# A decoder layer in one launch: spreads built later, three projections begun on the high part, three idle matmuls, orders re-planned

## The chip, the cores and the metric

The kernel runs on the 8 cores of one Trainium2 chip. Every core has its own four of the 32 batches and all the weights; the cores do not talk to each other. The metric is the device time of the slowest core in microseconds.

## What is computed

The input x is 32 batches of 128 tokens by 256 channels, with a context of the same size. Three blocks, each behind a layernorm and added to x:

```
x = x + attn(layernorm(x))           # 16 heads; softmax over the QUERY axis, then only
                                     # Out[e,a,x] = sum_b A[e,a,b] * V[e,a,x]: a weight per token and head times v
x = x + xattn(layernorm(x), ctx)     # 16 heads, keys and values from ctx, |i - j| <= 64 kept, softmax over keys
x = x + experts(layernorm(x))        # router softmax over 8 experts, the best 2, each a 256x256 matrix;
                                     # out = sum over the two of (expert_out + prob) * weight
```

## The kernel before, in words

A core's four batches are two groups (g = 0, 1) of two. Everything is float32; five weights, the router, the experts and what they multiply are split into a rounded high part and a low remainder, so that a product is three fast matmuls (high x high, high x low, low x high; `PRODUCTS`, L1185) in place of a slow float32 one. A split takes ScalarE for the high part (`split_high`, `high_h1`, `high_c`, `high_h3`; L525 to L547) and VectorE for the low one (`split_low`, `low_h1`, `low_c`, `low_h3`; L747, L801). GpSimd splits the eight chunks of expert weights (L443 to L451).

The work of a group runs: layernorm (`statistics`, the power -1/2 on GpSimd in `invert_deviation`, L477, then `normalize`, L775); the turn of h by TensorE (`turn`, L1187); projections (`project_half` for k1 and q1, L1245; v1, k2, v2); the keys and queries laid out by SyncE's transfers (`lay`, L355); scores, maximum on VectorE, exponentials on ScalarE (`self_exps`, L595), their inverted sums, and `self_weights` (L1340), which sums the weights of each token; `spread_w` (L1217) spreads those over the channels with a matrix `spread_group` that `make_spreads` (L915) builds from the identity, once, ahead of the first statistics. Then o1, the second layernorm, q2, cross scores, `cross_max` (L942), `cross_exps` (L613), `cross_turn`, `copy_turned` on either ScalarE or VectorE, `cross_attend`, o2, the third layernorm, `turn_h3`, `route` (L1397) and the eight expert units of a group (`run_experts`, L1410), each six matmuls of 512 columns; ScalarE with GpSimd (`scale_experts`, `add_experts`) and VectorE (`sum_experts`) add them up. Four stores end it.

A buffer of four units holds exponentials: unit n waits until `self_weights` (`cross_turn`) has read unit n - 4. PSUM has 8 banks; `BANK_USERS` (L38) lists who uses which bank in what order, and each user waits until the one before has been emptied.

Each engine runs its list strictly in the order written out by hand at the end of its block: SyncE L376 to L405 (the x, weights, key and query layouts of group 0, row biases, plain weights, layouts of group 1 for k1 then q1, the context of group 1, expert chunks), GpSimd L482 to L522, ScalarE L667 to L744, VectorE L1051 to L1182, TensorE L1424 to L1537. Four warm-up matmuls (L1205) stand at TensorE's start. `project_half` and `route` wait until the low part of the turned h is there (`emptied`) before their first matmul.

## Time and profile before

| | |
|---|---|
| runs shown | 124.06 and 125.41 us, median 124.74 us |
| profiled execution | 124.36 us; span of its slowest core 122.5 us (cores 117.0 to 122.5) |
| TensorE matmuls | busy 107.2 us, 88% of the span |
| VectorE | 89.1 us, 73% |
| ScalarE | 74.6 us, 61% |
| GpSimd | 43.2 us, 35% |
| chain that ended last | TensorE 46%, VectorE 21%, GpSimd 8%, transfers 7%, SyncE 6% |

The chain that ended last is followed back from the last instruction, at each step to what released it. PE is TensorE, PEld its weight loads, DVE VectorE, ACT ScalarE, POOL GpSimd, SPq SyncE's issues of transfers; L12 is line 12 of the kernel. A float32 matmul shows as two records, a split one as one. A busy share is a mean over stages with different limits, so the stretches are read one by one.

### The profile page before, as it was taken

To read this page: it belongs to the slowest core of one execution; us is meant where nothing else is said; L and a number is where in the kernel's file an instruction comes from. 1 tells how busy PE (TensorE), PEld (TensorE's weight loads), DVE (VectorE), ACT (ScalarE), POOL (GpSimd) and SP (SyncE) were. 2 spreads that over 40 slices of the span, in tenths; PEclk is the share of its full clock that TensorE was granted. 3 is DMA by queue.
4 is the path that set the end of the run, shared out by engine and by line. 5 is a ranking of instruction groups with operands and counts; after the bars stand their busy time and mean duration, and the time that the engine had idled before them with its cause. 6 is when DMAs were issued, how large, how long until landed. Compare 5 with 4: busy or idle time off the path is not lost.

```text
span 122.5 us, 2769 instructions; the slowest of 8 cores (117.0 to 122.5 us)
## 1 busy us (share of the span) xinstructions
PE 107.2 (88%) x858; PEld 83.8 (68%) x858; DVE 89.1 (73%) x329; ACT 74.6 (61%) x319; POOL 43.2 (35%) x63
## 2 busy tenths in 40 slices
PE   5919998999999997799887989979999994999990
PEld 2316986899887875556665677658877863978860
DVE  6967681665378869897999797979189796288332
ACT  4203947766399968963999989978966024102220
POOL 7720600007004899899524000100002763204440
PEclk9995999655699999999999999999999999558998
DMA  3884037796367745300000000000000001100002
GB/s 92 188 245 162 0 89 95 76 138 165 90 134 224 185 165 157 92 0 3 0 5 3 0 0 5 0 0 3 5 3 0 3 0 43 43 5 0 0 0 86
DMA packets 6574, 7.66 MB, mean 63 GB/s; under 512 B 928, under 2 KB 4512, under 8 KB 6560
## 3 DMA queue, kind: packets, MB, share of 16 engines
q1 hardware_dynamic: 6560, 7.49, 25.6%
q8 instruction: 7, 0.11, 0.4%
q14 instruction: 7, 0.06, 0.2%
HBM read 5.91 MB, written 0.52 MB: 53 GB/s over the span
## 4 chain that ended last, share of the span: by engine, by line
PE 46%; DVE 21%; POOL 8%; DMA 7%; SPq 6%; issue 6%; ACT 4%; DVEq 0%; POOLq 0%; ACTq 0%
PE bank L1419 17%; DMA expert_raw<-experts 5%; PE bank L1240 5%; DVE bank L949 4%; PE bank L1192 4%; PE bank L1334 4%; SPq L361 3%; PE bank L1389 3%; POOL w_experts L450 3%; PE bank L1405 3%; PE bank L1365 3%; DVE h L779 3%; DVE spread_group L923 3%; PE bank L1308 3%; POOL w_experts L445 2%
## 5 line engine op out<-in xcount | busy, mean ns | idle before, releaser
L1419 PE MATMUL bank<-w_experts,turned_h 128*128 128x512 f32 x96 | 26.1, 429 | 0.0
L604 ACT ACTIVATE e<-bank,nmax 128x128 f32<-128x128 f32 x64 | 22.5, 400 | 5.0 <-PE bank L1348 3.6
L620 ACT ACTIVATE e<-bank,nmax 128x128 f32<-128x128 f32 x64 | 22.6, 388 | 3.2 <-DVE nmax L949 3.2
L1419 PEld LDWEIGHTS bank<-w_experts,turned_h 128*128 128x128 f32 x96 | 19.6, 209 | 4.4 <-issue 0.2
L465 POOL TENSOR_TENSOR y<-y,scaled 128x256 f32<-128x256 f32 x14 | 10.3, 737 | 26.4 <-ACT scaled L657 25.2
L949 DVE CUSTOM_DVE_ANT_0 bank<-bank,mask 128x128 f32<-128x128 f32 x64 | 16.3, 323 | 2.0 <-PE bank L1365 2.0
L604 ACT ACTIVATION_READ_ACCUMULATOR e<-bank,nmax 128x1 f32 x64 | 15.3, 239 | 0.0
L620 ACT ACTIVATION_READ_ACCUMULATOR e<-bank,nmax 128x1 f32 x64 | 14.5, 227 | 0.0
L878 DVE TENSOR_REDUCE nmax<-bank 128x4 f32<-128x512 f32 x16 | 10.6, 680 | 4.6 <-PE bank L1334 4.6
L480 POOL TENSOR_TENSOR rstd<-rstd,minus_half 128x2 f32<-128x2 f32 x6 | 4.2, 702 | 25.0 <-DVE rstd L773 25.0
L657 ACT ACTIVATE scaled<-bank,r_c 128x256 f32<-128x256 f32 x14 | 5.8, 474 | 11.6 <-PE bank L1419 11.6
L1047 DVE SCALAR_TENSOR_TENSOR y<-bank,r_c,y 128x256 f32<-128x256 f32 x18 | 8.7, 483 | 4.6 <-PE bank L1419 4.1
L445 POOL TENSOR_TENSOR w_experts<-expert_raw,one 128x512 fp32r<-128x512 f32 x8 | 8.2, 1041 | 8.2 <-DMA expert_raw<-experts 8.2
L1334 PE MATMUL bank<-laid_queries,keys_by_head 16*128 16x128 f32 x128 | 9.9, 307 | 0.5 <-ACT keys_by_head L568 0.4
L450 POOL TENSOR_TENSOR w_experts<-expert_raw,w_experts 128x512 fp32r<-128x512 f32 x8 | 10.1, 1272 | 0.2
L1334 PEld LDWEIGHTS bank<-laid_queries,keys_by_head 16*128 16x128 f32 x128 | 8.4, 206 | 1.8 <-issue 1.0
L1192 PE MATMUL bank<-ident,h 128*128 128x128 f32 x24 | 4.3, 309 | 5.3 <-DVE h L779 5.3
L949 DVE DVE_READ_ACCUMULATOR2_ANT nmax<- 128x1 f32 x64 | 8.9, 139 | 0.0
L1374 PE MATMUL bank<-ident,e 128*128 128x128 f32 x64 | 8.6, 277 | 0.3 <-ACT e L620 0.2
L1374 PEld LDWEIGHTS bank<-ident,e 128*128 128x128 f32 x64 | 7.1, 141 | 2.2 <-ACT e L620 1.2
L1192 PEld LDWEIGHTS bank<-ident,h 128*128 128x128 f32 x24 | 2.8, 153 | 7.4 <-DVE h L779 3.9
L1210 PE MATMUL bank<-r_wide 128*128 128x512 f32 x8 | 6.6, 974 | 1.5 <-DVE r_wide L940 1.5
(127 smaller groups left out, 200.5 us busy)
## 6 DMA issues: line engine op xcount, KB each, us to landing
expert_raw<-experts SPq DMA_DIRECT2D x8, 256.0 KB, 4.0
e<-w_split SPq DMA_DIRECT2D x3, 256.0 KB, 6.3
x_in<-x SPq DMA_DIRECT2D x2, 256.0 KB, 4.3
c_in<-ctx SPq DMA_DIRECT2D x2, 256.0 KB, 5.8
e_t<-w_split SPq DMA_DIRECT2D x1, 512.0 KB, 7.9
laid_keys<-keys SPq DMA_DIRECT2D x8, 64.0 KB, 3.3
laid_queries<-queries SPq DMA_DIRECT2D x8, 64.0 KB, 2.5
w_o<-w_out SPq DMA_DIRECT2D x1, 512.0 KB, 6.6
```

Source lines behind the costliest of these rows:

```text
L445: nc.gpsimd.tensor_tensor(WE[:, 0, k], expert_raw[:, k % STAGED], one[:].to_broadcast([P, CHUNK]), ALU.mult)\
L450: nc.gpsimd.tensor_tensor(WE[:, 1, k], expert_raw[:, k % STAGED], WE[:, 0, k], ALU.subtract)\
L465: nc.gpsimd.tensor_tensor(y[g][:, b, :], y[g][:, b, :], scaled[:, n % SCALED, :], ALU.add).then_inc(added[b], 1)
L604: last = nc.scalar.activation(e1[:, n % SLOTS, k, :], held(f"s{u}", g)[:, k * P:(k + 1) * P], ACT.Exp, bias=nmax1[g][:, u, k:k + 1], scale ...
L620: last = nc.scalar.activation(e2[:, n % SLOTS, k, :], held(f"c{u}", g)[:, k * P:(k + 1) * P], ACT.Exp, bias=nmax2[g][:, u, k:k + 1], scale ...
L878: nc.vector.tensor_reduce(nmax1[g][:, u, :], held(f"s{u}", g).rearrange("p (s a) -> p s a", a=P), AX.X, ALU.max, negate=True).then_inc(sel ...
L949: last = nc.vector.tensor_tensor_reduce(scores, scores, mask[:], 1.0, MASKED, ALU.add, ALU.min, nmax2[g][:, u, s:s + 1])
L1047: nc.vector.scalar_tensor_tensor(out=y[g][:, b, :], in0=held(f"f{f}", g)[:, k * D:(k + 1) * D], scalar=r_c[g][:, b, e:e + 1], in1=y[g][:, ...
L1192: last = nc.tensor.transpose(held(name, g)[:, k * P:(k + 1) * P], source[:, b, c * P:(c + 1) * P], ident[:])
L1334: last = nc.tensor.matmul(held(f"s{2 * j + b}", g)[:, k * P:(k + 1) * P], keys_by_head[row:row + HD, e % 8].rearrange("r c t -> r (c t)"), ...
L1374: last = nc.tensor.transpose(held(f"t{u}", g)[:, k * P:(k + 1) * P], e2[:, n % SLOTS, k, :], ident[:])
L1419: last = nc.tensor.matmul(held(f"f{f}", g), turned_h3[g][:, xp, c, b * TOK:(b + 1) * TOK], WE[:, wp, c * EX // 2 + f // PAIR, :], start=(k ...
```

## The change

The spreads are built on VectorE after `copy_q1_second(1)`, no longer ahead of the first statistics. `PRODUCTS` puts both products of the high part of the moving operand first, and `project_half` and `route` wait at first for the high part alone, and for the low part ahead of the third product (`low_part`). `keep_warm` is a new matmul of the identity with 256 columns of `warm_in`, into a bank that the router of group 1 overwrites; three stand ahead of `turn_h3(1)`, and `run_experts(0, 7)` moves behind that turn. q1 of group 1 and its turn come earlier, k2 of group 0 later. All orders but SyncE's and the bank list are written anew; in what is cut, the cross attention's copies of turned exponentials are dealt anew between ScalarE (9 in place of 10) and VectorE (7 in place of 6).

```diff
...
@@ -37,26 +37,26 @@
 
 BANK_USERS = [
     ("warm", 0, 7), ("turn_h1", 0, 0), ("turn_c", 0, 1), ("k1a", 0, 2), ("k1b", 0, 3),
-    ("q1a", 0, 4), ("q1b", 0, 5), ("v1", 0, 6), ("turn_h1", 1, 7), ("k2", 0, 0),
...
@@ -492,21 +492,21 @@
             residual1(0)
             residual1(1)
             split_experts_high(0)
+            split_experts_low(0)
             split_experts_high(1)
-            split_experts_low(0)
+            split_experts_low(1)
             split_experts_high(2)
-            split_experts_low(1)
             split_experts_low(2)
             split_experts_high(3)
             split_experts_low(3)
             split_experts_high(4)
+            split_experts_low(4)
             invert_deviation(2, 0)
-            split_experts_low(4)
-            residual2(0)
             split_experts_high(5)
-            split_experts_low(5)
             split_experts_high(6)
             split_experts_high(7)
+            residual2(0)
+            split_experts_low(5)
             split_experts_low(6)
             split_experts_low(7)
             invert_deviation(2, 1)
@@ -670,18 +670,17 @@
             high_c(0)
             copy_k1_first(0)
             split_high("v1")
+            copy_q1_first(0)
             split_high("k2")
-            copy_q1_first(0)
+            high_h1(1)
             split_high("v2")
             add_v1(0)
-            high_h1(1)
             order_keys(0)
-            copy_k2_even(0)
+            copy_q1_first(1)
             copy_k1_first(1)
             self_exps(0, 0)
             self_exps(0, 1)
             self_exps(0, 2)
-            copy_q1_first(1)
             self_exps(0, 3)
             self_exps(0, 4)
             self_exps(0, 5)
@@ -689,11 +688,12 @@
             self_exps(0, 7)
             self_exps(1, 0)
             self_exps(1, 1)
+            self_exps(1, 2)
             high_c(1)
-            self_exps(1, 2)
             self_exps(1, 3)
             self_exps(1, 4)
             self_exps(1, 5)
+            copy_k2_even(0)
             self_exps(1, 6)
             self_exps(1, 7)
             copy_h2(0)
...
@@ -1049,71 +1048,71 @@
                         in1=y[g][:, b, :], op0=ALU.mult, op1=ALU.add).then_inc(added[b], 1)
 
             make_warm()
-            make_spreads()
             make_halves()
             statistics1(0)
             normalize1(0)
             split_low("k1")
+            low_h1(0)
+            statistics1(1)
             scale_biases()
+            split_low("q1")
+            copy_k1_second(0)
+            normalize1(1)
+            split_low("v1")
+            copy_q1_second(0)
+            split_low("k2")
+            low_h1(1)
+            split_low("v2")
             make_even_bias()
-            low_h1(0)
-            split_low("q1")
-            statistics1(1)
-            copy_k1_second(0)
-            split_low("v1")
-            split_low("k2")
-            copy_q1_second(0)
-            normalize1(1)
             low_c(0)
-            split_low("v2")
-            low_h1(1)
+            copy_q1_second(1)
+            make_spreads()
             self_max(0, 0)
             self_max(0, 1)
+            copy_k1_second(1)
+            self_invert(0, 0)
             self_max(0, 2)
-            copy_k1_second(1)
             self_max(0, 3)
             self_max(0, 4)
...
@@ -1182,7 +1182,7 @@
             sum_experts(1, 7)
         @block.tensor
         def _(pe):
-            PRODUCTS = ((0, 0), (0, 1), (1, 0))
+            PRODUCTS = ((0, 0), (1, 0), (0, 1))
 
             def turn(name, g, source):
                 wait(pe, *freed_before(name, g))
@@ -1209,6 +1209,11 @@
                     pe.wait_ge(warm_ready, 1)
                 nc.tensor.matmul(held("warm", 0), warm_in[:, 0:P], warm_in, start=True, stop=True).then_inc(warmed, 1)
 
+            def keep_warm(name, g):
+
+                wait(pe, *freed_before(name, g))
+                nc.tensor.matmul(held(name, g)[:, TOK2:2 * TOK2], ident[:], warm_in[:, 0:TOK2], start=True, stop=True)
+
             def turn_w(g):
 
                 pe.wait_ge(w_copied, g + 1)
@@ -1232,10 +1237,17 @@
                 pe.wait_ge(ln_done[3], g + 1)
                 turn("turn_h3", g, h[g])
 
-            def project_rows(name, g, turned, m, to):
+            def low_part(k, name, g):
+
+                if k == 2:
+                    pe.wait_ge(emptied[name], g + 1)
+
+            def project_rows(name, g, turned, m, to, low=None):
 
 
                 for k, (wp, xp) in enumerate(PRODUCTS):
+                    if low:
+                        low_part(k, low, g)
                     for c in range(C):
                         last = nc.tensor.matmul(to, W[name][:, wp, c, m * P:(m + 1) * P],
                                                 turned[:, xp, c, :],
@@ -1245,10 +1257,10 @@
             def project_half(name, m, g, turned):
 
                 pe.wait_ge(w_low[name], 1)
-                pe.wait_ge(emptied["turn_h1"], g + 1)
+                pe.wait_ge(rounded["turn_h1"], g + 1)
                 bank_name = name + "ab"[m]
                 wait(pe, *freed_before(bank_name, g))
-                project_rows(name, g, turned, m, held(bank_name, g)[:, 0:TOK2]).then_inc(filled[bank_name], 1)
+                project_rows(name, g, turned, m, held(bank_name, g)[:, 0:TOK2], low="turn_h1").then_inc(filled[bank_name], 1)
 
             def project_turned(name, g, turned):
 
@@ -1397,10 +1409,11 @@
             def route(g):
                 if g == 0:
                     pe.wait_ge(router_ready, 2)
-                pe.wait_ge(emptied["turn_h3"], g + 1)
+                pe.wait_ge(rounded["turn_h3"], g + 1)
                 wait(pe, *freed_before("logits", g))
                 for b in range(PAIR):
                     for k, (wp, xp) in enumerate(PRODUCTS):
+                        low_part(k, "turn_h3", g)
                         for c in range(C):
                             last = nc.tensor.matmul(logits(g)[:, b, :], turned_h3[g][:, xp, c, b * TOK:(b + 1) * TOK],
                                                     router_t[:, wp, c, :], start=(k == 0 and c == 0),
@@ -1431,44 +1444,44 @@
             project_k1(0, 1)
             project_q1(0, 0)
             project_q1(0, 1)
+            turn_h1(1)
             project_v1(0)
-            turn_h1(1)
-            project_k2(0)
+            project_q1(1, 0)
+            project_q1(1, 1)
             project_k1(1, 0)
             self_scores(0, 0)
+            project_k1(1, 1)
             self_scores(0, 1)
-            project_k1(1, 1)
             self_scores(0, 2)
-            project_q1(1, 0)
-            project_q1(1, 1)
+            self_weights(0, 0)
+            self_scores(0, 3)
             project_v2(0)
-            self_weights(0, 0)
             self_weights(0, 1)
             self_weights(0, 2)
-            self_scores(0, 3)
+            project_v1(1)
             self_weights(0, 3)
-            project_v1(1)
             self_scores(1, 0)
+            self_weights(0, 4)
             self_scores(1, 1)
-            self_weights(0, 4)
+            self_scores(1, 2)
             self_weights(0, 5)
             self_weights(0, 6)
             self_weights(0, 7)
             turn_c(1)
             turn_w(0)
-            self_scores(1, 2)
+            project_k2(0)
             spread_w(0)
-            self_scores(1, 3)
-            project_o1(0)
             self_weights(1, 0)
             self_weights(1, 1)
+            self_weights(1, 2)
+            project_o1(0)
+            self_weights(1, 3)
+            self_scores(1, 3)
             project_k2(1)
-            self_weights(1, 2)
-            self_weights(1, 3)
             project_v2(1)
             self_weights(1, 4)
+            self_weights(1, 5)
             turn_h2(0)
-            self_weights(1, 5)
             self_weights(1, 6)
             self_weights(1, 7)
             project_q2(0, 0)
...
+            cross_scores(1, 1)
+            cross_turn(0, 7)
+            cross_attend(0, 2)
+            turn_r(0)
+            cross_attend(0, 3)
             project_q2(1, 1)
-            cross_attend(0, 1)
-            cross_scores(1, 0)
-            cross_turn(0, 4)
-            cross_turn(0, 5)
-            cross_turn(0, 6)
-            cross_turn(0, 7)
-            turn_r(0)
-            cross_attend(0, 2)
-            cross_attend(0, 3)
-            cross_scores(1, 1)
             project_o2(0)
             cross_turn(1, 0)
             cross_turn(1, 1)
-            cross_turn(1, 2)
             cross_scores(1, 2)
             cross_scores(1, 3)
+            cross_turn(1, 2)
             cross_turn(1, 3)
             turn_h3(0)
             cross_attend(1, 0)
             cross_attend(1, 1)
             route(0)
+            cross_turn(1, 4)
             run_experts(0, 0)
-            cross_turn(1, 4)
-            cross_turn(1, 5)
             run_experts(0, 1)
             run_experts(0, 2)
-            cross_attend(1, 2)
+            cross_turn(1, 5)
             cross_turn(1, 6)
             cross_turn(1, 7)
-            run_experts(0, 3)
+            cross_attend(1, 2)
             turn_r(1)
             cross_attend(1, 3)
+            run_experts(0, 3)
+            project_o2(1)
             run_experts(0, 4)
-            project_o2(1)
             run_experts(0, 5)
             run_experts(0, 6)
+            keep_warm("logits", 1)
+            keep_warm("logits", 1)
+            keep_warm("logits", 1)
+            turn_h3(1)
             run_experts(0, 7)
-            turn_h3(1)
             route(1)
             run_experts(1, 0)
             run_experts(1, 1)
```

## Rows read from the trace of the kernel before

**Rows 1.** Page, TensorE's granted clock in 40 slices of the span, tenths of 2.4 GHz.
```profile
PEclk9995999655699999999999999999999999558998
```

**Rows 2.** Cores view: span and mean granted clock of two cores.
```profile
core 0: 122.5 us, clock 0.911
...
core 4: 117.3 us, clock 0.971
```

**Rows 3.** Timeline, core 0, start: start us, duration us, engine line, operation, count, [idle].
```profile
2.15 3.27 DVE L923 COPY spread_group<-group_of_row 128x256 f32<-128x256 f32 x1
...
7.02 0.70 POOL L480 TENSOR_TENSOR rstd<-rstd,minus_half 128x2 f32<-128x2 f32 x1 [1.74 <-DVE rstd L773]
```

**Rows 4.** Timeline, core 4, start and group 0's first exponentials.
```profile
2.14 1.40 DVE L923 COPY spread_group<-group_of_row 128x256 f32<-128x256 f32 x1
...
5.51 0.70 POOL L480 TENSOR_TENSOR rstd<-rstd,minus_half 128x2 f32<-128x2 f32 x1
...
9.99 0.63 PE L1192 MATMUL bank<-ident,c_in 128*128 128x128 f32 x4 [1.38 <-DMA c_in<-ctx]
...
19.94 1.89 DVE L878 TENSOR_REDUCE nmax<-bank 128x4 f32<-128x512 f32 x3 [2.57 <-PE bank L1334]
20.75 0.37 ACT L604 ACTIVATE e<-bank,nmax 128x128 f32<-128x128 f32 x1 [1.20 <-DVE nmax L878]
...
32.08 0.57 ACT L604 ACTIVATE e<-bank,nmax 128x128 f32<-128x128 f32 x1
```

**Rows 5.** Timeline, core 0, q1 twice, scores, exponentials, first cross scores.
```profile
13.49 1.60 PE L1240 MATMUL bank<-turned_h,w_q 128*128 128x256 f32 x12
...
22.30 0.37 ACT L604 ACTIVATE e<-bank,nmax 128x128 f32<-128x128 f32 x1 [0.94 <-DVE nmax L878]
...
24.48 2.08 PE L1334 MATMUL bank<-laid_queries,keys_by_head 16*128 16x128 f32 x16
...
26.48 2.93 PE L1240 MATMUL bank<-turned_h,w_q 128*128 128x256 f32 x12
...
38.23 0.41 ACT L604 ACTIVATE e<-bank,nmax 128x128 f32<-128x128 f32 x1
...
54.74 1.26 PE L1365 MATMUL bank<-keys,queries 32*128 32x256 f32 x16 [0.21 <-ACT queries L552]
```

**Rows 6.** Windows, core 0: stretch, length, busy PE PEld DVE ACT POOL, clock, DMA.
```profile
24.00:27.00 3.00, 3.00 (x21) 2.55 (x21) 1.48 (x3) 2.61 (x16) 0.00 (x0) 0.50 0.99 119
```

**Rows 7.** Windows, core 4, the same stretch.
```profile
24.00:27.00 3.00, 3.00 (x44) 2.67 (x44) 2.33 (x9) 3.00 (x18) 2.40 (x2) 1.00 0.51 135
```

**Rows 8.** Timeline, core 0, GpSimd's queue around the power of normalize 2.
```profile
48.14 1.04 POOL L445 TENSOR_TENSOR w_experts<-expert_raw,one 128x512 fp32r<-128x512 f32 x1
49.14 0.70 POOL L480 TENSOR_TENSOR rstd<-rstd,minus_half 128x2 f32<-128x2 f32 x1
49.80 1.27 POOL L450 TENSOR_TENSOR w_experts<-expert_raw,w_experts 128x512 fp32r<-128x512 f32 x1
```

**Rows 9.** Timeline, core 0, TensorE: router of group 0, then the tail.
```profile
82.83 1.47 PE L1405 MATMUL bank<-router_t,turned_h 128*128 128x8 f32 x12 [0.45 <-issue]
...
94.86 1.89 PE L1319 MATMUL bank<-w_o,o 128*128 128x256 f32 x8
...
96.39 4.47 PE L1419 MATMUL bank<-w_experts,turned_h 128*128 128x512 f32 x18
...
101.43 0.66 PE L1192 MATMUL bank<-ident,h 128*128 128x128 f32 x4 [0.56 <-DVE h L779]
...
103.50 2.13 PE L1405 MATMUL bank<-router_t,turned_h 128*128 128x8 f32 x12 [1.41 <-DVE turned_h L803]
...
105.49 13.72 PE L1419 MATMUL bank<-w_experts,turned_h 128*128 128x512 f32 x48
```

**Rows 10.** Windows, core 4, expert matmuls alone: busy PE and PEld, clock, DMA.
```profile
105.50:113.50 8.00, 8.00 (x37) 6.58 (x36) 1.00 0.01 2
```

**Rows 11.** Windows, core 2, all engines, within its last experts.
```profile
114.30:118.00 3.70, 3.70 (x16) 3.08 (x15) 1.57 (x4) 0.84 (x2) 1.97 (x3) 0.81 0.00 0
```

More of the change, by code:

```diff
@@ L713, in _ @@
             cross_exps(0, 7)
-            copy_turned(0, 4)
+            copy_turned(0, 6)
             spread_r(0)
@@ L1103, in _ @@
             self_invert(1, 2)
-            self_max(1, 5)
+            weigh_v(0)
+            low_c(1)
+            self_invert(1, 3)
             add_x1(0)
             statistics2(0)
-            self_invert(1, 3)
             self_max(1, 6)
@@ L1145, in _ @@
             statistics3(0)
-            copy_turned(1, 2)
+            cross_max(1, 4)
             normalize3(0)
-            cross_max(1, 4)
+            copy_turned(1, 0)
+            cross_max(1, 5)
             low_h3(0)
-            cross_max(1, 5)
             cross_max(1, 6)
+            router_max(0)
+            copy_turned(1, 4)
             cross_max(1, 7)
-            router_max(0)
             route_share(0)
@@ L1158, in _ @@
             invert_r(1)
-            copy_turned(1, 7)
+            copy_turned(1, 5)
+            copy_turned(1, 6)
             route_weights(0)
```

66 lines of the change are left out of this document (33 added, 33 removed), and 39 rows, old and new, of the table BANK_USERS.

## The prediction

> **What bounds the kernel now.** I read four views in this order.
>
> The clock line of the page comes first [rows 1]. A digit of 9 is TensorE at its upper level of 2.4 GHz, a 5 is its lower level of 1.2 GHz. Core 0 shows three stretches at the lower level: one early, one of some 10 us in group 0's self attention, one at the end.
>
> Then the cores side by side [rows 2]: core 0 takes 122.5 us at a mean clock of 0.911, core 4 takes 117.3 us at 0.971 with the same program. Core 4 is a picture of this kernel with less bad luck, so I use it as a ruler. The time is that of the slowest core.
>
> Then the start in order of time. On core 0 the copy of `spread_group` stood on VectorE for 3.27 us, and rstd of group 0 reached GpSimd's power at 7.02 us [rows 3]. On core 4 the copy took 1.40 us and the power began at 5.51 us, at once behind GpSimd's clears. Its exponentials began at 20.75 us, those of core 0 at 22.30 us [rows 4, 5].
>
> Then the middle and the tail. Eight units of exponentials lie between the first and the ninth unit. Core 4 needs 32.08 - 20.75 = 11.33 us for them, ScalarE being the limit; core 0 needs 38.23 - 22.30 = 15.93 us [rows 4, 5]. The difference of 4.60 us goes with the clock: 0.50 on core 0 and 1.00 on core 4 from 24 to 27 us [rows 6, 7]. From the ninth unit to the first cross scores core 0 takes 54.74 - 38.23 = 16.51 us [rows 5]. In the tail everything hangs on TensorE: `project_o2(1)`, three expert units, an idle 0.56 us, the last turn, an idle 1.41 us, `route(1)` in 2.13 us and 48 expert matmuls in 13.72 us [rows 9]. The latter two ran partly at the lower level: `route(0)` took 1.47 us [rows 9], and core 4 does 36 whole expert matmuls in 8.00 us, 0.222 us each [rows 10].
>
> **The change, part by part, on core 0.** The profiled execution took 124.36 us, 1.86 us more than its span; the median shown is 124.74 us, 0.38 us above it.
>
> *Spreads moved.* `normalize1(0)` no longer queues behind the spreads, but the power still waits for GpSimd's clears. So core 0 gets core 4's start and no better: 7.02 - 5.51 = 1.51 us earlier. `turn_c(0)` then waits for the context's transfer, as on core 4, where TensorE waited 1.38 us for it and began at 9.99 us [rows 4]. I take the gain where it is used, at the first exponential: 22.30 - 20.75 = **1.55 us**. Bounds: 0.8 us if this core's context lands half of that 1.38 us later, 1.55 us otherwise. The three spread instructions now stand before `self_max(0, 0)`. VectorE idles 2.57 us there on core 4, waiting for scores [rows 4]; the copy costs at most the 1.40 us seen beside GpSimd, and GpSimd is idle by then. So it costs nothing; without that idle time it would cost up to 2.1 us (with two reductions of about 0.3 us).
>
> *k1/q1 on the high part.* In group 0 this saves nothing: the low part is done while TensorE waits for the context. In group 1 the low part is ready within the first four matmuls. The extra waits sit before the fifth matmul, with nothing else queued that could run. Price zero; if VectorE is late, what is late is k1's second half, then the key layout. *Router on the high part* likewise: `run_experts(0, 7)` covers the low part in group 1. In group 0 a `cross_max` and a copy now precede the low part, so I count nothing there.
>
> *q1(1) and turn_h1(1) earlier, v2, k2 and the scores re-ordered.* SyncE's order is unchanged, but its wait for q1 of group 1 ends right behind that for k1, and the context and expert loads queued behind it move up with it. TensorE no longer has q1's 12 matmuls between score blocks; at the lower level they took 2.93 us, at the upper 1.60 us [rows 5]. But the new order leaves long runs of scores with only half of k1 between them, and it was scores with half of k1 that ran before core 0's fall. So I expect the fall on most cores again, with v2(0) and v1(1) still inside it and exponentials waiting for weights behind them. Of the 4.60 us lost I take away q1's share, 2.93 - 1.60 = 1.33 us, and keep 3.27 us. Gain **1.3 us**. Bounds: 4.6 us if it stays at the upper level; 0 if v1(1)'s 12 matmuls take q1's place in the low stretch; -1.3 us if k2(0)'s 12 fall into it too.
>
> *GpSimd's order.* Before, the power of rstd for normalize 2 ran at 49.14 us straight behind the split of chunk 4 [rows 8]. Now one more split (1.27 us [rows 8]) precedes it, but experts load earlier by the stage's shift, so the whole queue starts earlier. On ScalarE one copy of k2 moves in among the exponentials (some 1 us); against that a wait for weights goes. From the ninth unit to the first cross scores I keep 16.51 us: **0**. Bounds -1.3 and +1.3 us, one split either way.
>
> *Cross attention re-ordered.* Four expert units instead of five stand ahead of `project_o2(1)`; a unit costs 4.47 / 3 = 1.49 us [rows 9]. TensorE was full there, but turn and attend now depend on ScalarE's last exponentials and VectorE's copies among the routing steps. I take **0.6 us**, bounds 1.49 and -1.0 us; a copy or maximum in the wrong place costs about that.
>
> *Tail.* Counted from the end of `project_o2(1)` at 94.86 + 1.89 = 96.75 us to the last expert matmul at 119.21 us, 22.46 us [rows 9]. After: three expert units to 4.11 us; three idle matmuls, six float32 records of 256 columns like `project_o2`'s at 1.89 / 8 = 0.236 us, 1.42 us; the turn 0.66; `run_experts(0, 7)` 1.49; `route(1)` 1.47; 48 x 0.222 = 10.66. Sum 19.81 us, gain **2.6 us**. The idle matmuls themselves cost: h was ready 0.56 us behind the third unit, so they delay the turn by 1.42 - 0.56 = 0.86 us. They pay only if the clock holds.
>
> Sum: 1.55 + 1.3 + 0 + 0.6 + 2.6 = 6.0 us, so 124.36 - 6.0 = **118.4 us**.
>
> **Rivals.**
>
> *The middle does not fall.* For it: core 4 kept 1.00 [rows 7]. Against it: fewer projections among the scores now. It gives 118.4 - 3.3 = 115.1 us.
>
> *The clock falls in the tail all the same.* The turn and the router are still light work and lie on both sides of one unit. Then `route(1)` takes 2.13 and the experts 13.72 us: 0.66 + 3.06 us more, 122.1 us. That the last idle of 1.41 us is filled speaks against it.
>
> *A slower clock with all cores dense.* Core 2 ran its last experts at a granted 0.81 [rows 11]. If the cores, now closer together and without the low stretch, all meet this through the 48 matmuls, they take 10.66 / 0.81 = 13.16 us, 2.5 us more: 120.9 us. The Trainium skill ("TensorE: Matmul & The Clock Gate", Part 1, "The HAM clock gate") speaks against this change here: once three cores of a die run dense matmuls, a current limit takes that die to 13/16 of the clock. By that rule the tail would come out at this rival's time; the 0.81 of core 2 agrees with 13/16.
>
> *The low level lasts (the other side).* If it holds from the scores through k2(0), `spread_w(0)` and `project_o1(0)`, which now stand ahead of or among the weights that exponentials wait for, three score blocks cost 1.0 us more each (2.08 us was one at the lower level [rows 5]; half is my estimate of the upper), k2 1.3, and 12 float32 records 12 x 0.236 = 2.8: 7.1 us, hence 125.5 us. It decides from about 38 us on, when the second group's exponentials need `self_weights(1, 0)`. Core 0 was back before that.
>
> *The change does nothing at the start,* because the context binds everywhere: 118.4 + 1.55 = 120.0 us; inside the range.
>
> **How the numbers follow.** The forecast with its bounds has 0.50 (the start that gives nothing included), the middle at the upper level 0.17, 0.81 in the tail 0.12, a fall in the tail 0.13, the lasting low level 0.08. The range reaches from the second case to the fourth, **115.1 to 122.3 us**, and leaves out the last case and the outer edges of two. 2% of 124.74 us, about what a measurement of this kernel can tell from no change, puts the limits at 122.2 and 127.2 us. Slower by over 2% needs the last case with a mishap more: 0.04. Within 2%: the rest of that case, half of the fall in the tail and the upper edge of the forecast: 0.13. Faster: **0.83**.
>
> **What would show it.** Right, if: the power of group 0 begins near 5.5 us on every core; first exponentials come near 20.8 us; a stretch at 0.50 stands between 21 and 34 us on most cores and the ninth unit starts near 35.4 us; the clock stays at 1.00 from `project_o2(1)` to the end with 48 expert matmuls in about 10.7 us; the turn begins some 5.5 us behind `project_o2(1)`. Wrong, if: scores wait for something other than the key layout; the exponentials of group 1 wait for `spread_w(0)` or k2(0); `project_o2(1)` comes no earlier after the first cross scores than its 40.1 us now; or the tail shows 0.50 or 0.81.

## The result, and the profile after

The changed kernel takes 118.69 us (median of 11 executions) against 124.75 us before (10 executions): ratio 0.9495, 95% interval 0.9444 to 0.9546. The ratios here compare undisturbed executions only, so they can differ a little from the ratio of the medians, and most of the profiled executions of the experiments below are disturbed ones. Forecast: 118.4 us. The profiled execution took 117.54 us; its slowest core is core 1.

The clock line of its page, where [rows 1] had three stretches of 5:

```profile
span 115.7 us, 2781 instructions; the slowest of 8 cores (113.7 to 115.7 us)
...
PEclk9999999999999999557999999999999999999998
```

The cores side by side, beside [rows 2]. They lie 2.0 us apart, where they lay 5.5 us apart before:

```profile
core 0: 114.4 us, clock 0.951
core 1: 115.7 us, clock 0.966
...
core 7: 113.7 us, clock 0.951
```

Core 1 has the best clock and the longest span. Two stretches on cores 0 and 1 (columns: stretch, its length, busy time and count of PE, PEld, DVE, ACT, POOL, granted clock, DMA share, GB/s):

```profile
core 0: us, PE busy (x) PEld busy (x) DVE busy (x) ACT busy (x) POOL busy (x), PEclk, DMA share, GB/s
24.00:27.00 3.00, 3.00 (x28) 2.39 (x27) 2.01 (x6) 3.00 (x19) 2.46 (x2) 0.50 1.05 282
90.00:112.00 22.00, 21.18 (x102) 17.53 (x100) 15.57 (x50) 6.24 (x17) 10.10 (x14) 1.00 0.05 16
...
core 1: us, PE busy (x) PEld busy (x) DVE busy (x) ACT busy (x) POOL busy (x), PEclk, DMA share, GB/s
24.00:27.00 3.00, 3.00 (x38) 2.67 (x36) 1.90 (x4) 3.00 (x19) 2.02 (x2) 1.00 0.55 137
90.00:112.00 22.00, 22.00 (x107) 18.55 (x106) 15.89 (x51) 6.71 (x19) 10.83 (x15) 1.00 0.04 13
```

From 24 to 27 us seven cores stand at 0.50; core 1 doesn't. In the tail all eight stand at 1.00; before, every core fell there. The tail of core 0, in order of time (columns: start, time, engine, line, operation, tiles, count, idle time before), answers to [rows 9]:

```profile
89.80 1.89 PE L1331 MATMUL bank<-w_o,o 128*128 128x256 f32 x8
91.34 4.46 PE L1432 MATMUL bank<-w_experts,turned_h 128*128 128x512 f32 x18
95.64 1.46 PE L1215 MATMUL bank<-r_wide,ident 128*128 128x256 f32 x6
96.94 0.60 PE L1192 MATMUL bank<-ident,h 128*128 128x128 f32 x4
97.29 1.62 PE L1432 MATMUL bank<-w_experts,turned_h 128*128 128x512 f32 x6
98.75 1.40 PE L1418 MATMUL bank<-router_t,turned_h 128*128 128x8 f32 x12
100.01 11.17 PE L1432 MATMUL bank<-w_experts,turned_h 128*128 128x512 f32 x48
```

No idle time is left in it, and from the end of `project_o2(1)` to the last expert matmul it takes 100.01 + 11.17 - 89.80 - 1.89 = 19.49 us, on the other cores 19.48 or 19.49.

Where core 0 gained, stage by stage: first exponential 22.30 to 21.04 (1.26 us), first to ninth unit 15.93 to 13.73 (2.20), ninth unit to first cross scores 16.51 to 16.64 (-0.13), from there to `project_o2(1)` 40.12 to 38.39 (1.73), tail 22.46 to 19.49 (2.97), together 8.0 us, the 8.1 us of its span with what lies behind the tail. Where the 2.20 us come from shows in ScalarE's lines with idle time ahead of them, between the first unit and the ninth, before and then after:

```profile
28.23 0.47 ACT L552 ACTIVATE queries<-bank,bcol 128x256 f32<-128x256 f32 x1 [1.62 <-PE bank L1240]
...
32.69 0.37 ACT L604 ACTIVATE e<-bank,nmax 128x128 f32<-128x128 f32 x1 [2.58 <-PE bank L1348]
```

```profile
30.20 0.37 ACT L604 ACTIVATE e<-bank,nmax 128x128 f32<-128x128 f32 x1 [2.06 <-PE bank L1360]
...
34.77 0.37 ACT L604 ACTIVATE e<-bank,nmax 128x128 f32<-128x128 f32 x1 [0.23 <-DVE nmax L877]
```

Before, ScalarE waited 1.62 us for q1's matmuls ahead of its copy of group 1's queries, and 2.58 us for the sum of weights that frees a buffer. After, that copy stands ahead of the exponentials, and the waits are 2.06 and 0.23 us: 1.91 us less, and one copy fewer.

But core 1 now ends the execution, 1.3 us later. It has its ninth unit 3.5 us before core 0 (31.30 against 34.77 us) and its first cross scores 0.7 us after it (52.11 against 51.41). GpSimd and VectorE of core 1 show why:

```profile
43.17 1.27 POOL L450 TENSOR_TENSOR w_experts<-expert_raw,w_experts 128x512 fp32r<-128x512 f32 x1
44.40 0.70 POOL L480 TENSOR_TENSOR rstd<-rstd,minus_half 128x2 f32<-128x2 f32 x1
...
45.21 2.09 DVE L778 TENSOR_SCALAR h<-x,moments,rstd 128x256 f32<-128x256 f32 x2 [1.75 <-POOL rstd L480]
...
47.35 1.11 PE L1192 MATMUL bank<-ident,h 128*128 128x128 f32 x4 [3.26 <-DVE h L778]
```

The power for normalize 2 stands at once behind the fifth expert split; VectorE waits for it, TensorE stands idle 3.26 us, and core 1's clock falls from 46.5 to 53.4 us. On cores 3 and 7 the same power waited for VectorE instead, here on core 7:

```profile
44.57 0.70 POOL L480 TENSOR_TENSOR rstd<-rstd,minus_half 128x2 f32<-128x2 f32 x1 [1.44 <-DVE rstd L772]
```

The other five fallen cores lie in between. On core 5, in order of time:

```profile
43.42 1.29 POOL L450 TENSOR_TENSOR w_experts<-expert_raw,w_experts 128x512 fp32r<-128x512 f32 x1
43.75 0.99 DVE L772 TENSOR_SCALAR rstd<-moments 128x2 f32<-128x2 f32 x1
...
44.82 0.70 POOL L480 TENSOR_TENSOR rstd<-rstd,minus_half 128x2 f32<-128x2 f32 x1
```

VectorE's addition for rstd, 0.17 us on core 7 where GpSimd stood idle, took 0.99 us here and ended within 0.03 us of the fifth split; on all five it took 0.30 to 1.20 us and ended so. There too the split held the power, through VectorE, by some 0.1 to 1.0 us.

So keeping the clock in the middle gained nothing on core 1: GpSimd's queue was next.

### The profile page after: what moved, and what is told of

Same layout as the page of the kernel before. It is cut to its first block, busy times and chain, and to the rows that moved or that the text cites. A ratio compares the mean times of both kernels' runs of the same rounds, so it can differ in the third digit from the quotient of the medians.

```text
span 115.7 us, 2781 instructions; the slowest of 8 cores (113.7 to 115.7 us)
## 1 busy us (share of the span) xinstructions
PE 101.7 (88%) x864; PEld 79.0 (68%) x864; DVE 87.2 (75%) x330; ACT 73.8 (64%) x318; POOL 43.1 (37%) x63
## 4 chain that ended last, share of the span: by engine, by line
PE 51%; DMA 12%; POOL 11%; SPq 9%; DVE 8%; issue 5%; ACT 3%; DVEq 0%; ACTq 0%
PE bank L1432 19%; SPq L361 6%; POOL w_experts L450 6%; DMA c_in<-ctx 5%; PE bank L1386 5%; POOL w_experts L445 4%; PE bank L1377 4%; DMA expert_raw<-experts 4%; PE bank L1401 4%; PE bank L1320 3%; PE bank L1192 3%; PE bank L1331 3%; PE bank L1418 2%; DMA laid_keys<-keys 2%; PE bank L1309 2%
## 5 line engine op out<-in xcount | busy, mean ns | idle before, releaser
L1432 PE MATMUL bank<-w_experts,turned_h 128*128 128x512 f32 x96 | 23.3, 396 | 0.0
L1432 PEld LDWEIGHTS bank<-w_experts,turned_h 128*128 128x128 f32 x96 | 17.7, 188 | 3.8 <-issue 0.2
L604 ACT ACTIVATION_READ_ACCUMULATOR e<-bank,nmax 128x1 f32 x64 | 19.5, 359 | 0.0
L620 ACT ACTIVATION_READ_ACCUMULATOR e<-bank,nmax 128x1 f32 x64 | 15.8, 247 | 0.0
L1386 PE MATMUL bank<-ident,e 128*128 128x128 f32 x64 | 9.4, 279 | 0.3 <-ACT e L620 0.3
L1346 PE MATMUL bank<-laid_queries,keys_by_head 16*128 16x128 f32 x128 | 8.1, 283 | 0.9 <-ACT keys_by_head L568 0.9
L1346 PEld LDWEIGHTS bank<-laid_queries,keys_by_head 16*128 16x128 f32 x128 | 7.0, 186 | 2.0 <-ACT keys_by_head L568 1.0
L1377 PE MATMUL bank<-keys,queries 32*128 32x256 f32 x64 | 7.5, 440 | 0.4 <-ACT queries L552 0.4
```

The source lines that it names most:

```text
L604: last = nc.scalar.activation(e1[:, n % SLOTS, k, :], held(f"s{u}", g)[:, k * P:(k + 1) * P], ACT.Exp, bias=nmax1[g][:, u, k:k + 1], scale ...
L620: last = nc.scalar.activation(e2[:, n % SLOTS, k, :], held(f"c{u}", g)[:, k * P:(k + 1) * P], ACT.Exp, bias=nmax2[g][:, u, k:k + 1], scale ...
L1346: last = nc.tensor.matmul(held(f"s{2 * j + b}", g)[:, k * P:(k + 1) * P], keys_by_head[row:row + HD, e % 8].rearrange("r c t -> r (c t)"), ...
L1377: last = nc.tensor.matmul(to, queries2[g][row:row + QUADRANT, b, c, :], keys2[g][row:row + QUADRANT, :, b, c, :], start=True, stop=True)
L1386: last = nc.tensor.transpose(held(f"t{u}", g)[:, k * P:(k + 1) * P], e2[:, n % SLOTS, k, :], ident[:])
L1432: last = nc.tensor.matmul(held(f"f{f}", g), turned_h3[g][:, xp, c, b * TOK:(b + 1) * TOK], WE[:, wp, c * EX // 2 + f // PAIR, :], start=(k ...
```

## The experiments

**The parts of the change on the kernel before.** First the spreads alone:

```diff
-            make_spreads()
             make_halves()
...
             low_h1(1)
+            make_spreads()
             self_max(0, 0)
```

> The kernel before, with only the spreads moved behind the first normalize. My theory (the start gives what the earlier rstd gives, about 1.5 us where it is used): pow of group 0 at 5.4 to 5.6 us on every core instead of 7.0 on six of them, the spread_group copy at about 0.3 us, first exponentials near 20.8 us, and as nothing behind them has changed, 124.7 - 1.5 = 123.2 us, ratio 0.988 (0.980 to 0.996). Rival (the context's transfer binds TensorE in any case, and the start gives nothing at the end): the same early pow, but first exponentials and time as before, ratio 0.997 to 1.003. Second rival (an earlier start brings the clock's fall on cores that escaped it): ratio above 1.003.

Measured: 123.83 us against 124.90, ratio 0.9931 (0.9848 to 1.0015). The power began at 5.37 to 5.57 us on all cores, the copy took 0.28 to 0.30 us. First exponentials came at 19.7 to 21.9 us, on average 20.68 where before had 21.50. So the copy did hold the start, and what arrives is 0.8 us on average, not the 1.5 of a core that had the long copy; in time it can't be told from nothing.

Then the tail alone:

```diff
-            run_experts(0, 7)
+            keep_warm("logits", 1)
+            keep_warm("logits", 1)
+            keep_warm("logits", 1)
             turn_h3(1)
+            run_experts(0, 7)
```

> The kernel before, with only the three idle matmuls ahead of the last turn and the expert unit run_experts(0, 7) moved behind that turn. My theory (the tail's gain is the clock that is held at its upper level, and it can be had without the rest of the change): granted clock 1.00 from project_o2(1) to the end on every core, 19.5 to 19.8 us instead of 22.46 from the end of project_o2(1) to the last expert matmul of core 0, 124.7 - 2.7 = 122.0 us, ratio 0.978 (0.972 to 0.986). Rival (the clock in the tail was held by what the new order did ahead of project_o2(1), four expert units in place of five): the tail still falls to 0.50, the idle matmuls cost their 0.86 us on top of the route that is now covered, ratio 0.995 to 1.007.

Measured: 123.09 us against 124.90, ratio 0.9948 (0.9886 to 1.0009), a smaller effect than I expected, with an interval that includes no change. In the tail it did what the theory says: 19.22 to 19.28 us on all eight cores where before had 20.84 to 23.02, with no fall in the tail. The clock can be held there without the new order ahead of it, and the rival falls. Where the clock would not have fallen, the edit gains nothing: in the kernel with the spreads alone, cores 4 and 7 kept 1.00 in the tail and took 19.28 and 19.29 us. The stages ahead still decide which core is last, so not all of it shows in the time.

**What in the tail holds the clock.** Two kernels: without the idle matmuls, and also with the expert unit back ahead of the turn.

```diff
-            keep_warm("logits", 1)
-            keep_warm("logits", 1)
-            keep_warm("logits", 1)
             turn_h3(1)
             run_experts(0, 7)
```

> The changed kernel without the three idle matmuls; run_experts(0, 7) stays behind the last turn. Theory (the idle matmuls hold the clock): without them TensorE stands idle about 0.6 us ahead of the turn, the granted clock falls to 0.50 in the tail on most cores, route(1) and the first experts lose 1.5 to 3.7 us less the 0.86 us that the idle matmuls cost: 119.5 to 121.5 us, ratio to before 0.957 to 0.973. Rival (the expert unit moved behind the turn holds the clock by itself, the idle matmuls are mere cost): clock 1.00 to the end, 0.86 us less than the changed kernel, 117.8 us, ratio 0.943.

```diff
-            keep_warm("logits", 1)
-            keep_warm("logits", 1)
-            keep_warm("logits", 1)
-            turn_h3(1)
             run_experts(0, 7)
+            turn_h3(1)
```

> The changed kernel without the idle matmuls and with run_experts(0, 7) back ahead of the last turn, so that the tail is that of before behind the new order. Without the idle matmuls but with the unit behind the turn the clock stayed at 1.00 on all eight cores. Theory (the unit that now covers the copies between turn and router holds the clock by itself): here TensorE is idle for 0.56 and 1.41 us again [rows 9], the granted clock falls to 0.50 on most cores, and from the end of project_o2(1) to the last expert matmul it takes 20.8 to 23.0 us instead of 18.6: 120.5 to 122.5 us, ratio to before 0.966 to 0.982. Rival (what holds the clock is the new order ahead of project_o2(1)): clock 1.00, 19.3 us as on the cores of before that did not fall, 119.0 us, ratio 0.953.

Without the idle matmuls: 118.60 us, ratio 0.9426 (0.9155 to 0.9698), too wide to set it apart from the changed kernel. The trace settles it. Core 5's TensorE behind `project_o2(1)`:

```profile
95.56 4.46 PE L1432 MATMUL bank<-w_experts,turned_h 128*128 128x512 f32 x18
100.25 0.66 PE L1192 MATMUL bank<-ident,h 128*128 128x128 f32 x4 [0.23 <-DVE h L778]
100.66 1.63 PE L1432 MATMUL bank<-w_experts,turned_h 128*128 128x512 f32 x6
...
103.39 11.13 PE L1432 MATMUL bank<-w_experts,turned_h 128*128 128x512 f32 x48
```

The clock stayed at 1.00 on all eight cores, and the tail took 18.61 to 18.65 us: the three idle matmuls cost 0.86 us and buy nothing here. The five later kernels without them show the same, 18.61 to 18.65 us on all 40 cores. My theory fell and its rival stood. With the unit moved back as well: 120.07 us, ratio 0.9641 (0.9368 to 0.9914). TensorE of core 2, and then that core's stretch from 97 to 104 us:

```profile
96.96 1.78 PE L1418 MATMUL bank<-router_t,turned_h 128*128 128x8 f32 x12 [0.69 <-ACT turned_h L535]
98.60 12.79 PE L1432 MATMUL bank<-w_experts,turned_h 128*128 128x512 f32 x48
```

```profile
97.00:104.00 7.00, 6.88 (x29) 5.67 (x30) 4.56 (x25) 1.71 (x8) 1.45 (x2) 0.76 0.06 19
```

Four cores of eight fell in the tail (20.99 to 21.02 us), four did not (19.37 to 19.39). So the unit behind the turn is what held the clock; it gives 0.75 us where there is no fall and 2.4 us where there is one. Idle matmuls with the unit ahead of the turn were not run.

**The high part.** The waits undone, the order of products kept:

```diff
-                pe.wait_ge(rounded["turn_h1"], g + 1)
+                pe.wait_ge(emptied["turn_h1"], g + 1)
...
-                pe.wait_ge(rounded["turn_h3"], g + 1)
+                pe.wait_ge(emptied["turn_h3"], g + 1)
```

> The changed kernel with one part undone: k1, q1 and the router wait for both parts of the turned h at their start again; the order of their products is the new one. My price for this part was zero. Theory: in group 0 TensorE waits for the context anyway, and in group 1 and in route(1) the low part is there; first exponentials and first cross scores as in the changed kernel within 0.3 us, 118.7 us, ratio to before 0.947 to 0.953. Rival (beginning on the high part is where the start's gain comes from): first exponentials 0.5 to 1 us later, 119.5 us, ratio 0.957.

Measured: 119.98 us, ratio 0.9709 (0.9524 to 0.9894). First exponentials at 20.2 to 22.4 us, so the start is not where it pays. But from the first cross scores to `project_o2(1)` no core took less than 38.76 us, against 38.39, and the tail took 19.74 to 19.78 against 19.49. So 0.37 us lie before the tail, where TensorE now stands idle 0.32 us before `route(0)` on all eight cores, and 0.25 to 0.29 in it: 0.6 us that I had priced at zero.

**The middle.** First more idle matmuls, in the changed kernel:

```diff
+            keep_warm("s0", 0)
+            keep_warm("s0", 0)
             self_scores(0, 0)
             project_k1(1, 1)
+            keep_warm("s2", 0)
             self_scores(0, 1)
+            keep_warm("s4", 0)
             self_scores(0, 2)
             self_weights(0, 0)
+            keep_warm("s6", 0)
             self_scores(0, 3)
```

> The changed kernel with five more idle matmuls among the first self scores of group 0, where TensorE waits for the key layout and where the granted clock fell to 0.50 soon after on seven of eight cores. Theory (what the fall costs in the middle doesn't reach the end, as the normalize behind self attention waits for GpSimd's power at 44.4 to 45.9 us on every core, fallen or not): where the idle matmuls hold the clock, the ninth unit of exponentials starts at 31 to 32 us instead of 34 to 35, the power stays at 44.4 us or later, first cross scores near 51 us, time within 0.5 us of 118.7, ratio to before 0.947 to 0.955. Rival (the fall costs its 3.3 us to the end): first cross scores near 48 us and 115.4 us, ratio 0.925. If the clock falls all the same on most cores, nothing is told apart and the time is 118.7 to 119.5 us.

Measured: 120.25 us, ratio 0.9732 (0.9569 to 0.9894), slower than any case expected. Six cores kept their clock through the first scores, or lost it for 3.4 us at the start alone, but all six fell from 32.6 to 35.4 us on, and cores 3 and 4, fallen until 42.8 and 43.5 us, had their first cross scores at 55.4 and 55.5 us. The late fall alone doesn't explain that: cores 1 and 2 fell from 33.5 and 33.7 to 36.9 and 37.1 us and had theirs at 49.7 and 50.1 us. Cores 3 and 4 also had group 1's keys late; more on that below.

Then GpSimd's order, with and without the idle matmuls of the tail:

```diff
             split_experts_low(3)
+            invert_deviation(2, 0)
             split_experts_high(4)
             split_experts_low(4)
-            invert_deviation(2, 0)
```

> The changed kernel with only GpSimd's power for normalize 2 of group 0 moved ahead of its fifth expert split; the idle matmuls stay. In the profile of the changed kernel core 1 alone kept its clock through self attention (eight units in 10.96 us, others 13.7), and it was the slowest, because its power at 44.40 us followed the fifth split at once. Theory (GpSimd's order is what took back the gain of a middle that doesn't fall): cores that keep the clock now have first cross scores about 2.7 us behind the last self exponential, near 48.5 us instead of 52.1; cores whose clock falls are as before at 50.6 to 52 us. As the slowest of eight sets the time, 118.7 us becomes about 117.7, ratio to before 0.943 (0.936 to 0.952). Rival (core 1 was late for its own fall at 46.5 us, which came first): first cross scores of an unfallen core stay at 51 us or later, ratio 0.950.

> The changed kernel without the three idle matmuls, and with GpSimd's power for normalize 2 of group 0 ahead of its fifth expert split instead of behind it. Without the idle matmuls alone, the way from the end of project_o2(1) to the last expert matmul took 18.61 to 18.65 us on all eight cores, against 19.48 to 19.49 us with them, and the slowest cores (0 and 3, spans 117.9 and 117.3 us) had their power at 47.1 and 46.95 us straight behind the fifth split, their exponentials ending 1.1 us or less behind it. Theory (two mechanisms set the slowest core: GpSimd's five splits ahead of the power, and a fall of the clock that comes late, behind the ninth unit): with the power ahead of the split no core has its first cross scores later than 2.9 us behind its last self exponential except those whose clock falls behind the ninth unit; 0.9 us less in the tail and some 1.5 us less on the cores that GpSimd held: 116.3 us, ratio to before 0.933 (0.925 to 0.945). Rival (GpSimd's power is early but the split behind it then holds expert units, or the power's wait for rstd holds the splits): TensorE waits for weights of experts 4 to 7 of group 0, first to last cross stage longer than 38.4 us, ratio 0.950 or more.

Measured: 118.99 us, ratio 0.9650 (0.9517 to 0.9783) with the idle matmuls, and 118.12 us, 0.9544 (0.9398 to 0.9689) without. The mechanism was there: on all 16 cores the power now comes 3.45 to 3.47 us ahead of the end of the self exponentials, as it does wherever GpSimd isn't late, and no split holds it. It has a price, though: normalize 2 now runs beside the fifth split and takes 2.04 or 2.05 us, where it took 1.72 or 1.73 on the fallen cores of the changed kernel, and the first cross scores come 2.93 to 2.95 us behind the end of the exponentials in place of 2.62 or 2.63. The time did not fall, above all because the slowest core was slow for something else. Core 1 of the second kernel, VectorE and TensorE, and then two stretches with the clock:

```profile
25.19 1.26 DVE L877 TENSOR_REDUCE nmax<-bank 128x4 f32<-128x512 f32 x2
30.75 0.69 DVE L834 COPY keys_by_head<-laid_keys 128x1024 f32<-128x1024 f32 x1 [4.31 <-issue]
31.36 0.17 DVE L886 RECIPROCAL rsum<-sum 128x4 f32<-128x4 f32 x1
...
26.25 1.69 PE L1252 MATMUL bank<-turned_h,w_v 128*128 128x256 f32 x12
31.59 0.66 PE L1360 MATMUL bank<-e,rsum 128*32 128x128 f32 x8 [3.65 <-DVE rsum L886]
```

```profile
24.00:29.00 5.00, 3.94 (x43) 3.36 (x40) 2.33 (x6) 5.00 (x31) 2.55 (x2) 1.00 0.92 164
31.00:43.00 12.00, 11.41 (x106) 9.74 (x107) 7.86 (x23) 5.92 (x32) 9.11 (x8) 0.50 0.72 189
```

VectorE stands for 4.31 us before its copy of group 1's laid keys; "issue" names no engine, and what the copy needs is a transfer. Behind it queue the reciprocals of group 0, so the weights on TensorE wait 3.65 us, and then the clock falls until 43.7 us: first cross scores at 55.73 us. Over the changed kernel and the six variants of it so far, 56 cores in all, 13 have a span above 116.5 us. Nine of these fell from 29.9 to 34.0 us until 40 us or later, with that copy at 29.7 us or later; the other four had their power behind the fifth split, as core 1 of the changed kernel. Nineteen more of the 56 had the copy as late and stayed below 116.5 us; on 16 of these the clock had fallen at 20.3 to 25.7 us already.

**The late keys.** Two edits, each alone and together, on the kernel without idle matmuls and with the early power. One moves the plain weight loads (512 KB) on SyncE's queue from ahead of the key layout to behind the fourth expert load; the other moves the copy on VectorE and one block of scores on TensorE:

```diff
-            load_plain()
             lay_k1(1)
...
             load_experts(3)
+            load_plain()
```

> The kernel without idle matmuls and with the power ahead of the fifth split, and with one thing more: SyncE issues the two plain weight loads (256 KB each, w_o and w_q) behind the fourth expert load instead of just ahead of group 1's key layout. In the runs so far the slowest cores had their group 1 keys laid latest: on core 1 of the kernel without this edit the four key transfers were issued by 23.6 us, but VectorE's copy of them began only at 30.75 us, having stood idle 4.31 us for it, with the reciprocals of group 0's fourth unit queued behind; TensorE then stood idle, its clock fell from 30.1 to 43.7 us, and the first cross scores came at 55.73 us. On core 1 of the changed kernel the same copy began at 27.26 us. Theory (the transfers wait behind the plain loads in the queue, and what is late in the slowest core is this layout): the copy begins at 25.5 to 27.5 us on all cores, no fall that starts between 29 and 36 us, first cross scores at 49 to 51.5 us everywhere; 118.1 us becomes 115 to 116, ratio to before 0.925 (0.918 to 0.935). Rival (the spread comes from somewhere else, such as the eight cores' common memory): the copy still begins at 27 to 31 us, and the ratio stays at 0.94 to 0.955. Second rival (w_o and w_q now come late for project_o1 and project_q2): project_o1(0) waits for its weights behind 41 us.

```diff
-            order_keys(1)
             self_invert(0, 3)
+            self_invert(0, 4)
+            order_keys(1)
             add_v2(0)
             add_v1(1)
-            self_invert(0, 4)
...
-            self_scores(1, 0)
             self_weights(0, 4)
+            self_scores(1, 0)
```

> The kernel without idle matmuls and with the power ahead of the fifth split, and with VectorE's copy of group 1's laid keys moved behind the reciprocals of units 3 and 4 of group 0, and the weights of unit 4 ahead of group 1's first scores on TensorE; loads as before. Theory (a late layout holds the slowest core because everything on VectorE queues behind the copy that waits for it): the exponentials of units 7 and 8 no longer stop for it, TensorE's idle time ahead of the weights of unit 3 (3.91 us on the slowest core of the kernel with the power early) goes down to under 1.5 us, falls behind 29 us become rarer, 118.1 us becomes 116.5 to 117.5, ratio 0.932 to 0.945. Rival (group 1's own scores need the keys in any case, so the ninth unit comes no earlier): ninth unit at 35 us on cores with a late layout, as before, ratio 0.945 to 0.955.

> Both edits together: the plain loads behind the fourth expert load, and VectorE's copy of the laid keys behind the reciprocals of units 3 and 4. If the late layout is the cause, most of the gain is in the first edit and the second adds little, within 0.5 us: 115 to 116 us, ratio 0.920 to 0.933. If only the queue behind VectorE's wait mattered, the time is that of the second edit alone.

Measured: loads later 115.83 us, ratio 0.9280 (0.9224 to 0.9335); copy later 116.16 us, 0.9287 (0.9213 to 0.9361); both 115.99 us, 0.9297 (0.9236 to 0.9358). All three lie wholly below the interval of the changed kernel, and below that of the kernel they are edits of (0.9398 to 0.9689). With the loads moved, VectorE no longer stands idle before the copy on five of eight cores, here on core 4; on the other three it stands 0.68 to 1.39 us:

```profile
27.19 1.29 DVE L877 TENSOR_REDUCE nmax<-bank 128x4 f32<-128x512 f32 x2 [0.98 <-PE bank L1346]
28.40 0.69 DVE L834 COPY keys_by_head<-laid_keys 128x1024 f32<-128x1024 f32 x1
```

It began at 27.1 to 28.6 us on all cores, later than the 25.5 to 27.5 us that I had put down, as VectorE's own work ahead of it now ended last on most of them. With the copy moved instead, the keys still land as late as 30.5 us, but nothing queues behind the wait that could run. Either is enough and the two don't add up, as expected of one cause. No core of these 24 has a span above 113.7 us, or its first cross scores later than 51.5 us. Of the 16 executions of the three kernels, profiled or not, two still have one core at 116.5 and 117.5 us, so a late core has become rare and has not gone. The Trainium skill ("DMA: Bandwidth & Descriptors", "Queues, rings and completion order") says that on each DMA engine the descriptors of a queue are consumed in ring order. The trace agrees: 64 KB transfers issued by 23.6 us behind 512 KB of weights were waited for until 30.75 us. On the eight cores of that kernel the last of them landed at 28.1 to 30.8 us; without the weights ahead, at 26.6 to 28.1 us.

Last, the idle matmuls among the scores once more, on the kernel with both edits (diff as above):

> The kernel with both edits (plain loads later, copy of the laid keys behind two reciprocals), and the five idle matmuls among the first self scores of group 0 once more. Alone on the changed kernel they kept the clock up through the first scores on most cores, eight units in 11.6 us instead of 13.7, but three cores then stood idle waiting for late keys, fell from 33 us on and were the slowest (118.4 and 118.6 us of span). With the keys in time, theory (that fall was the keys' and not the idle matmuls'): no core has first cross scores later than 51.2 us, spans 111 to 113 us against 111.4 to 113.6 without the idle matmuls, 115.0 us, ratio 0.915 to 0.928. Rival (the clock falls somewhere in self attention in any case, and later costs more): falls from 32 to 40 us on most cores, first cross scores at 51 to 53 us, 116 to 117.5 us, ratio 0.930 to 0.940.

Measured: 117.87 us, ratio 0.9308 (0.9188 to 0.9428), no better. Two cores now kept 1.000 throughout, and six had eight units in 11.63 to 11.64 us. But other transfers were late next. TensorE's `project_o1(0)` waited for the plain weights, which I had moved behind four expert loads, on six of eight cores, longest on core 2. In the second fence VectorE's router split on core 1 waits for the router, which no edit moved:

```profile
42.28 1.99 PE L1309 MATMUL bank<-w_o,turned_o 128*128 128x256 f32 x8 [2.31 <-DMA w_q<-w_plain]
```

```profile
39.05 0.37 DVE L753 CAST router_t<-router_raw 128x16 fp32r<-128x16 f32 x1 [2.17 <-DMA router_raw<-router]
```

Neither of my two expectations for this run named this, though the second rival of the run with the loads moved had named the wait of `project_o1(0)`. Whether those idle matmuls pay with the plain loads left in place, or just behind the key layout, was not tried.

## Why the forecast held, step by step

- **Start.** The mechanism was right: power at 5.37 to 5.56 us on every core, a copy of 0.28 us. The size was that of the one core I took, 1.55 us; core 0 got 1.26, and the move alone 0.8 us on average.
- **High part.** Priced at nothing; it is worth some 0.6 us. In group 1 I had let `run_experts(0, 7)` cover the low part, and the tail is 0.25 us longer with the wait all the same. In group 0 "I count nothing" because the low part comes late there; that is just where a start without it helps.
- **Middle.** Seven cores fell as forecast, from 20.0 to 21.8 us until 30.2 to 32.1, and the ninth unit came at 33.9 to 34.8 us instead of 35.4. The term of 1.3 us was 2.2 on core 0. It was worked out from what q1's matmuls lose on TensorE; what counted was ScalarE's list, which lost a wait of 1.62 us and a copy.
- **GpSimd's order.** "From the ninth unit to the first cross scores I keep 16.51 us" held on seven cores (16.1 to 17.2) and failed on the one that ended last: 20.81 us. I had priced one split, 1.3 us. With the ninth unit early, the chain from the expert loads over five splits to the power sets the place, and the fall behind it comes on top. On five of the seven the split held the power too, by 1.0 us at most.
- **Cross attention.** Mis-sized: 1.7 us for the 0.6 that I took, some 0.4 of it the router's high part. The 1.3 us left are close to the 1.49 us of one expert unit fewer, so little of it came back; this part was not run by itself.
- **Tail.** 19.49 us for 19.81, clock 1.00 throughout. The reason was half wrong: "they pay only if the clock holds" left out that it holds without them.
- **Sum.** Core 0 gained 8.1 us where I had 6.0, and core 1 took 1.3 of that back. I started from a profiled execution of 124.36 us, and the one after took 117.54, while the median of 118.69 us lies 1.15 above that. So errors stood against each other, and that 118.4 comes so close is in part luck. The upper end of the range, 122.3 us, should read 122.1, the time of its case.

Of the rivals, the middle that doesn't fall (115.1 us) fails by its conclusion: core 1 didn't fall there and was the slowest, and the two cores of the last run that kept 1.000 throughout had their first cross scores at 50.8 and 51.4 us, no earlier than fallen ones. The fall in the tail and the slower clock are not in the profiled execution; by the rule of the Trainium skill ("TensorE: Matmul & The Clock Gate", Part 1, "The HAM clock gate") the tail could have run at 13/16, and the trace shows 1.00 on all eight cores through the 48 matmuls. One of the 11 executions took 129.5 us, with cores 0 to 3 at mean clocks of 0.80 to 0.88; it has no trace, so whether it met this rival stays open. The low level that lasts into the weights is real, though for another reason, late keys: nine cores of 56 in the runs above, with first cross scores 2 to 4.6 us behind the 51.1 us that the seven fallen cores of the changed kernel have on average, not the 7.1 of the forecast.

## What to carry to other kernels

Where the slowest of eight cores sets the time, sort the cores by what made each one late before pricing an edit: here GpSimd's queue and the late keys took turns, and an edit against the first alone didn't move the median. An instruction that waits for a transfer belongs behind everything on its in-order engine that is ready, and a transfer that is waited for belongs ahead of bulk loads with time to spare. Against a falling clock, try real work in the gap first: here one expert unit between turn and router held the clock on every core of six kernels, and three idle matmuls on top of it cost 0.86 us.

## What was not expected of the hardware

Falls of equal length ended differently by their place: in the changed kernel falls of some 10 us that began at 20.0 to 21.8 us left the first cross scores at 50.6 to 52.0 us; six falls of the same length in its variants that began at 29.9 to 33.4 us left them at 53.2 to 55.6 us. All six came with the copy of the keys at 29.7 us or later, so how much of this is the place and how much the keys is not shown. On a fallen core TensorE is still at work when the keys land (core 7 of the changed kernel came from `project_v1(1)` to the weights at 31.75 us without idle time); where the clock held, TensorE ran up against the late keys, stood idle 3.65 us and fell then (core 1 of the second kernel with the power early).

Work on GpSimd can stretch an instruction on VectorE several times over. In the changed kernel an addition of 128x2 took 0.17 us where GpSimd stood idle and up to 1.21 us beside an expert split, which it then ended with; the copy of `spread_group` took 3.27 us beside GpSimd's clears and 0.28 us later in the kernel.
